# Layer 0 attention: rotary embedding from one projection, its turned half brought by DMA, and splitting work dealt out anew

**Profiler page.** How to read it: one execution, slowest core, us unless ns; L and a number is a source line. 1 busy time by engine, 2 the same in 40 slices (tenths; PEclk the granted TensorE clock), 3 DMA queues, 4 the chain that set the end, 5 groups by cost and what they waited for, 6 DMA issues and landing times. The chain is left out here.

```text
span 2355.8 us, 30254 instructions
## 1 busy us (share of the span) xinstructions
PE 1857.3 (79%) x9058; PEld 893.1 (38%) x9058; DVE 1773.8 (75%) x3815; ACT 1002.6 (43%) x1963; POOL 866.3 (37%) x707
## 2 busy tenths in 40 slices
PE   4989889889555699659996955998556888829997
PEld 2434334333244233422324422334511333427775
DVE  4788888887555687359974667883368999869998
ACT  1334333333242367126991102663155666425553
POOL 3566666666403022130001021221104666534443
PEclk8999999999777799678997977997686988859998
DMA  2000000000001311051100004110011000020000
GB/s 88 3 5 6 3 5 5 3 5 3 28 1 45 108 43 29 12 173 29 42 22 2 1 29 134 43 43 3 19 28 27 0 0 0 0 91 1 0 0 18
DMA packets 71123, 64.53 MB, mean 27 GB/s; under 512 B 20978, under 2 KB 65524, under 8 KB 70356
## 3 DMA queue, kind: packets, MB, share of 16 engines
q1 hardware_dynamic: 70996, 63.00, 8.8%
HBM read 37.27 MB, written 19.92 MB: 24 GB/s over the span
## 5 line engine op out<-in xcount | busy, mean ns | idle before, releaser
L2188 ACT ACTIVATE l0a_core_probs<-bank 128x512 f32<-128x512 f32 x256 | 152.0, 597 | 325.2 <-PE bank L2101 319.3
L538 PE MATMUL bank<-stg_k_st,stg_q_st 48*128 48x512 bf16 (+3 forms) x768 | 171.8, 348 | 53.5 <-PEq L266 48.5
L1503 POOL TENSOR_TENSOR l3scan_hc<-l3scan_state,l3scan_c_sb 128x512 f32<-128x512 f32 x128 | 162.1, 1269 | 81.9 <-DVE l3scan_state L1485 73.2
L554 PE MATMUL bank<-stg_q_st,stg_k_st 64*128 64x512 bf16 (+3 forms) x768 | 166.2, 335 | 24.8 <-ACT l1a_core_probs L610 7.9
L2028 DVE TENSOR_REDUCE l0a_core_rowmax<-bank 128x1 f32<-128x512 f32 x256 | 168.8, 664 | 18.9 <-PE bank L2008 17.3
L1443 PE MATMUL bank<-l3scan_hc,ident 128*128 128x512 f32 x256 | 152.7, 687 | 30.1 <-DVE l3m_zs L1495 21.0
L591 DVE TENSOR_REDUCE l1f_core_rowmax<-bank 128x1 f32<-128x512 f32 x256 | 154.4, 670 | 10.2 <-PE bank L538 10.1
L2218 POOL TENSOR_TENSOR l0a_core_total<-l0a_core_total,l0a_core_probs 128x1024 f32<-128x1024 f32 x64 | 155.1, 2423 | 8.6 <-ACT l0a_core_probs L2188 1.6
L610 ACT ACTIVATE l1f_core_probs<-bank 128x512 f32<-128x512 f32 x256 | 138.0, 602 | 44.7 <-PE bank L554 41.4
L2008 PE MATMUL bank<-l0a_core_k_hi,l0a_core_q_split 128*128 128x512 f32 x256 | 150.2, 595 | 8.1 <-DVE l0a_core_rowmax L2028 5.1
L1485 DVE TENSOR_TENSOR_SCAN l3scan_state<-l3scan_decay,bank 128x512 f32<-128x512 f32 x128 | 153.9, 1207 | 1.5 <-ACT l3scan_decay L1465 1.5
(11 more groups left out here) (498 smaller groups left out, 4308.5 us busy)
## 6 DMA issues: line engine op xcount, KB each, us to landing
l3g_w<-in_l3f_w SPq DMA_DIRECT2D x18, 256.0 KB, 5.8
stg_q_st<-l1a_q_scr SPq DMA_DIRECT2D x32, 96.0 KB, 2.5
stg_k_st<-l1a_k_scr SPq DMA_DIRECT2D x32, 96.0 KB, 2.5
stg_q_st<-l1f_q_scr SPq DMA_DIRECT2D x32, 96.0 KB, 2.5
stg_k_st<-l1f_k_scr SPq DMA_DIRECT2D x32, 96.0 KB, 2.5
stg_q_st<-l2a_q_scr SPq DMA_DIRECT2D x32, 96.0 KB, 2.5
stg_k_st<-l2a_k_scr SPq DMA_DIRECT2D x32, 96.0 KB, 2.5
l3m_bc<-l3dt_part SPq DMA_DIRECT2D x48, 64.0 KB, 2.0
```

The costliest lines, as they stand in the source:

```text
L538: nc.tensor.matmul(bank_of["m", n][:, 0:keys_to(qt)], q_st[g][half(r), j, qt * P:(qt + 1) * P], k_st[g][half(r), j, 0:keys_to(qt)], start= ...
L554: nc.tensor.matmul(bank_of["e", n][:, q_from(kt):SEQ], k_st[g][with_max(r), j, kt * P:(kt + 1) * P], q_st[g][with_max(r), j, q_from(kt):SE ...
L1503: nc.gpsimd.tensor_tensor(hc[n % HC_RING][:, :], state[n % RING][:, :], c_sb[n % RING][:, :], ALU.mult).then_inc(hc_done, 1)
L2188: nc.scalar.activation(probs[p % 2][:, kt, h, :], e_bank[(p + s + (s >= SUM_AT)) % 2][:, :], ACT.Exp, scale=scale).then_inc(exp_done, 1)
```

**Old kernel.**

| | us |
|---|---|
| median of 3 runs | 2359.67 (2358.38 to 2360.65) |
| the profiled execution: time / its span | 2357.7 / 2355.8 |
| whole span: busy PE, DVE, ACT, POOL | 1857.3, 1773.8, 1002.6, 866.3 |
| 80 to 300 us: busy PE, DVE, ACT, POOL | 199.20, 181.72, 81.35, 144.52 |
| 300 to 520 us: busy PE, DVE, ACT, POOL | 200.07, 182.93, 81.44, 144.43 |
| 300 to 520 us: VectorE instructions | 254 |
| granted TensorE clock, 40 to 80, 80 to 300, 300 to 520 us | 0.71, 0.94, 0.93 of full |

**Reference program.**

```python
def _L0_attn_ref(x, Wq, Wk, Wv, Wo):
    H, KV, DH = (16, 4, 64)

    def _rotate_half(t):
        t1, t2 = (t[..., :DH // 2], t[..., DH // 2:])
        return jnp.concatenate([-t2, t1], axis=-1)
    B, L, D = x.shape
    G = H // KV
    q = (x @ Wq).reshape(B, L, H, DH)
    k = (x @ Wk).reshape(B, L, KV, DH)
    v = (x @ Wv).reshape(B, L, KV, DH)
    ...
    q = q * cos + _rotate_half(q) * sin
    k = k * cos + _rotate_half(k) * sin
    qg = q.reshape(B, L, KV, G, DH)
    scale = DH ** (-0.5)
    attn = jnp.einsum('bqkgd,bskd->bkgqs', qg, k) * scale
    attn = jax.nn.softmax(attn, axis=-1)
    out = jnp.einsum('bkgqs,bskd->bqkgd', attn, v).reshape(B, L, H * DH)
    return out @ Wo
```

**Patch.**

- The turned projections go. VectorE multiplies the one projection by cos and by sin out of the same bank (the sin table is loaded with its blocks of 32 rows exchanged), and four DMAs within SBUF exchange the 32-partition blocks of the sin product, into a third buffer; GpSimd adds that one. The turned weights are no longer loaded.
- The high parts of queries and keys are taken by ScalarE, at steps 3 and 4 of a unit, in place of VectorE; the remainder of the keys by GpSimd in place of VectorE.
- GpSimd's order changes: the last sum of a unit (kt = 3) stands at the head of the next unit, then the additions of the rotary embedding, the first sum, the remainders, the second sum.

```diff
--- before.py
+++ after.py
@@ -1834,9 +1834,10 @@
 PAIRS_PER_KV = PAIRS // A_KV
 A_STEPS = 2 * TPS
 Q_SLOTS = 4
-WITH_KEYS = 13
-WITHOUT_KEYS = 11
-SHARED0 = 2 * 4 + 2 + 2 * A_STEPS + 1
+WITH_KEYS = 11
+WITHOUT_KEYS = 10
+SHARED0 = 3 + 2 + 2 * A_STEPS + 1
+SWAP = 32
 PER_SEQ = PAIRS // 2 * (WITH_KEYS + WITHOUT_KEYS)
 LAST = BATCH - 1
 MIDDLE = PAIRS // 2
@@ -1857,8 +1858,8 @@
     with Stage(env, "l0a") as st:
         yT = st.sb("yT", [P, FULL])
         with Stage(env, "l0a_core") as sc:
-            wq, wq_turned = (sc.sb(n, [P, A_HEADS * A_DH]) for n in ("wq", "wq_turned"))
-            wk, wk_turned = (sc.sb(n, [P, A_KV, P]) for n in ("wk", "wk_turned"))
+            wq = sc.sb("wq", [P, A_HEADS * A_DH])
+            wk = sc.sb("wk", [P, A_KV, P])
             wv = sc.sb("wv", [P, A_KV * A_DH])
             wo = sc.sb("wo", [P, PAIRS, D])
             cos, sin = sc.sb("cos", [P, SEQ]), sc.sb("sin", [P, SEQ])
@@ -1870,8 +1871,8 @@
             q_max = [sc.sb(f"q_max{i}", [P, 2, SEQ], F32R) for i in range(Q_SLOTS)]
             k_hi = [sc.sb(f"k_hi{j}", [P, SEQ], F32R) for j in range(A_KV)]
             k_lo = [sc.sb(f"k_lo{j}", [P, 2, SEQ], F32R) for j in range(A_KV)]
-            q_t = [sc.sb(f"q_t{i}", [P, SEQ]) for i in range(2)]
-            k_t = [sc.sb(f"k_t{i}", [P, SEQ]) for i in range(2)]
+            q_t = [sc.sb(f"q_t{i}", [P, SEQ]) for i in range(3)]
+            k_t = [sc.sb(f"k_t{i}", [P, SEQ]) for i in range(3)]
             rowmax = [sc.sb(f"rowmax{i}", [P, A_STEPS]) for i in range(2)]
             m_t = [sc.sb(f"m_t{i}", [A_STEPS, P]) for i in range(2)]
             probs = [sc.sb(f"probs{i}", [P, TPS, 2, SEQ]) for i in range(2)]
@@ -1880,17 +1881,18 @@
             o_n = [sc.sb(f"o_n{i}", [P, SEQ]) for i in range(2)]
             ones = sc.sb("ones", [P, A_DH])
...
             v_staged = [sc.sem(f"v_staged{j}") for j in range(A_KV)]
             m_rows = [sc.sem(f"m_rows{i}") for i in range(Q_SLOTS)]
             e_bank, shared, o_bank, y_bank = bank[0:2], bank[2:5], bank[5:7], bank[7]
             SHARED = len(shared)
             SUM_AT = 3
             PIECES = 4
-            loads = [(wq[:, :], "l0a_wq"), (wq_turned[:, :], "l0a_wq_turned"), (cos[:, :], "l0a_cos"), (sin[:, :], "l0a_sin"),
-                     (wk[:, :, :], "l0a_wk"), (wk_turned[:, :, :], "l0a_wk_turned"), (wv[:, :], "l0a_wv"), (wo[:, :, :], "l0a_wo")]
+            loads = [(wq[:, :], dram["l0a_wq"]), (cos[:, :], dram["l0a_cos"]), (wk[:, :, :], dram["l0a_wk"])]
+            loads += [(sin[SWAP * i:SWAP * (i + 1), :], dram["l0a_sin"][SWAP * (i ^ 1):SWAP * (i ^ 1) + SWAP, :]) for i in range(P // SWAP)]
+            loads += [(wv[:, :], dram["l0a_wv"]), (wo[:, :, :], dram["l0a_wo"])]
             half = (slice(0, A_DH), slice(A_DH, P))
             rest = (half[1], half[0])
             m_row = (slice(A_DH, A_DH + 1), slice(0, 1))
@@ -1900,7 +1902,7 @@
                 @block.sync
                 def _(sp):
                     for dst, src in loads:
-                        sp.dma_start(dst, dram[src]).then_inc(loaded, 16)
+                        sp.dma_start(dst, src).then_inc(loaded, 16)
 
...
                 rope, ahead, turn = at(b, p, 3), at(b, p, 2), at(b, p, 1)
                 out = [("turn", turn, 0)] if is_real(turn) else []
-                q = [("q", rope, i) for i in range(2)] if is_real(rope) else []
-                k = [("k", rope, i) for i in range(2)] if is_real(rope) and keyed(rope) else []
+                q = [("q", rope, 0)] if is_real(rope) else []
+                k = [("k", rope, 0)] if is_real(rope) and keyed(rope) else []
                 m = [("m", ahead, s) for s in range(A_STEPS)] if is_real(ahead) else []
-                return q[0:1] + m[0:1] + q[1:2] + k[0:1] + m[1:2] + k[1:2] + out + m[2:]
+                return q + m[0:1] + k + m[1:2] + out + m[2:]
 
             def first_use(b, p):
 
@@ -1967,7 +1969,7 @@
                     n -= sum((WITHOUT_KEYS, WITH_KEYS)[i % 2] - len(uses(b, i)) for i in range(p))
                 return n, b
 
-            before = [(w, (0, p), i) for p in range(3) for w in "qk" if w == "q" or keyed((0, p)) for i in range(2)]
+            before = [(w, (0, p), 0) for p in range(3) for w in "qk" if w == "q" or keyed((0, p))]
             before += [("m", (0, 0), s) for s in range(A_STEPS)] + [("turn", (0, 0), 0)] + [("m", (0, 1), s) for s in range(A_STEPS)]
 
             def numbered(b, p):
@@ -1997,9 +1999,9 @@
                 out, kv = shared[n[0] % SHARED], p // PAIRS_PER_KV
                 pe.wait_ge(taken, count(n))
                 if what == "q":
-                    mm = nc.tensor.matmul(out[:, :], (wq, wq_turned)[s][:, p * P:(p + 1) * P], env.xT[:, bass.ts(b, SEQ)], start=True, stop=True)
+                    mm = nc.tensor.matmul(out[:, :], wq[:, p * P:(p + 1) * P], env.xT[:, bass.ts(b, SEQ)], start=True, stop=True)
                 elif what == "k":
-                    mm = nc.tensor.matmul(out[:, :], (wk, wk_turned)[s][:, kv, :], env.xT[:, bass.ts(b, SEQ)], start=True, stop=True)
+                    mm = nc.tensor.matmul(out[:, :], wk[:, kv, :], env.xT[:, bass.ts(b, SEQ)], start=True, stop=True)
                 elif what == "m":
                     h, qt = divmod(s, TPS)
                     if s == 0:
@@ -2022,7 +2024,9 @@
                     else:
                         wait_keys(dve, k_added, at(b, p, -PAIRS_PER_KV), 1)
                     dve.wait_ge(put, count(n) + 1)
-                    ins = nc.vector.tensor_tensor((q_t if what == "q" else k_t)[s][:, :], src[:, :], (cos, sin)[s][:, :], ALU.mult)
+                    straight, _, turned = q_t if what == "q" else k_t
+                    nc.vector.tensor_tensor(straight[:, :], src[:, :], cos[:, :], ALU.mult)
+                    ins = nc.vector.tensor_tensor(turned[:, :], src[:, :], sin[:, :], ALU.mult)
                 elif what == "m":
                     dve.wait_ge(put, count(n) + 1)
                     ins = nc.vector.tensor_reduce(rowmax[p % 2][:, s:s + 1], src[:, :], AX.X, ALU.max)
@@ -2041,7 +2045,11 @@
             def pool_rope(pool, unit, listed, what):
 
                 b, p = unit
-                pool.wait_ge(taken, count(use_of(listed, what, 1)) + SHARED)
+                pool.wait_ge(taken, count(use_of(listed, what, 0)) + SHARED)
+                if what == "q":
+                    wait_unit(pool, q_swapped, unit, 64, 64)
+                else:
+                    wait_keys(pool, k_swapped, unit, 64)
                 if what == "q":
                     wait_unit(pool, q_copied, at(b, p, -2), 2, 2)
                     nc.gpsimd.tensor_tensor(q_f[p % 2][:, :], q_t[0][:, :], q_t[1][:, :], ALU.add).then_inc(q_added, 1)
@@ -2049,12 +2057,12 @@
                     wait_keys(pool, k_low, at(b, p, -PAIRS_PER_KV), 2)
                     nc.gpsimd.tensor_tensor(k_f[:, :], k_t[0][:, :], k_t[1][:, :], ALU.add).then_inc(k_added, 1)
 
-            def dve_q_high(dve, unit):
+            def act_q_high(act, unit):
                 b, p = unit
-                wait_unit(dve, q_added, unit, 1, 1)
-                wait_unit(dve, e_ready, at(b, p, -Q_SLOTS), A_STEPS, A_STEPS)
+                wait_unit(act, q_added, unit, 1, 1)
+                wait_unit(act, e_ready, at(b, p, -Q_SLOTS), A_STEPS, A_STEPS)
                 for h in range(2):
-                    nc.vector.tensor_copy(q_split[p % Q_SLOTS][half[h], h, :], q_f[p % 2][half[h], :]).then_inc(q_high, 1)
+                    nc.scalar.copy(q_split[p % Q_SLOTS][half[h], h, :], q_f[p % 2][half[h], :]).then_inc(q_high, 1)
 
             def pool_q_low(pool, unit):
                 b, p = unit
@@ -2072,17 +2080,17 @@
                 for h in range(2):
                     nc.scalar.copy(q_max[p % Q_SLOTS][half[h], h, :], q_split[p % Q_SLOTS][half[h], h, :]).then_inc(q_copied, 1)
 
-            def dve_k_high(dve, unit):
+            def act_k_high(act, unit):
                 b, p = unit
-                wait_keys(dve, k_added, unit, 1)
-                wait_unit(dve, e_ready, at(b, p, PAIRS_PER_KV - 1 - PAIRS), A_STEPS, A_STEPS)
-                nc.vector.tensor_copy(k_hi[p // PAIRS_PER_KV][:, :], k_f[:, :]).then_inc(k_high, 1)
-
-            def dve_k_low(dve, unit):
+                wait_keys(act, k_added, unit, 1)
+                wait_unit(act, e_ready, at(b, p, PAIRS_PER_KV - 1 - PAIRS), A_STEPS, A_STEPS)
+                nc.scalar.copy(k_hi[p // PAIRS_PER_KV][:, :], k_f[:, :]).then_inc(k_high, 1)
+
+            def pool_k_low(pool, unit):
                 kv = unit[1] // PAIRS_PER_KV
-                wait_keys(dve, k_high, unit, 1)
+                wait_keys(pool, k_high, unit, 1)
                 for h in range(2):
-                    nc.vector.tensor_tensor(k_lo[kv][half[h], h, :], k_f[half[h], :], k_hi[kv][half[h], :], ALU.subtract).then_inc(k_low, 1)
+                    nc.gpsimd.tensor_tensor(k_lo[kv][half[h], h, :], k_f[half[h], :], k_hi[kv][half[h], :], ALU.subtract).then_inc(k_low, 1)
 
```

(73 more changed lines are left out.)

**Effect.** The edit saved 0.62% of the run time.

The changed kernel takes 2346.52 us (median of 18 runs, 2336.63 to 2357.34) against 2358.65 us (18 runs, 2356.09 to 2364.11) for the kernel before: ratio 0.9938, 95% interval 0.9926 to 0.995. It is faster by 0.6%, about 12 to 15 us, where 50 were forecast.

A forecast was written before the change was run, and what follows sets the result against it. TensorE and VectorE together were taken to bound the stage. The mean unit falls from 17.8 to 16.35 us, 46 us over 32 units, plus 4 us for the clock: 50 us, giving 2310 us (2278 to 2340, 8 in 10).

The forecast's parts named there:

- 1.3 us per unit saved on TensorE: TensorE, every unit: one query projection (about 0.87 us) and half a key projection (0.43 us) fewer, on average.
- a stall behind VectorE's key remainders removed: Units with keys: VectorE's two remainders last 4.43 us, TensorE stands 3.33 us; the change takes them off VectorE.
- a new but shorter stall on GpSimd: Units with keys: GpSimd's additions, sums and remainders form a new chain, such a unit falling from about 19.2 to 17.7 us.
- 4 us for a higher clock: TensorE's clock rises once the long stall is gone: 4 us added to the 46 us over 32 units.
- The chain: GpSimd in units with keys: key addition to 9.6, first sum to 12.0, query remainder to 14.6 us, then late denominator.
- late denominator: End of a unit with keys: the denominator comes late and costs about another microsecond.
- The exchange: Start of a unit with keys: query products ready about 3 us in, four transfers estimated at 3 us, keys at 8.3 us.
- The last exponential of such a unit: ScalarE, unit with keys: its step 6 query copy waits for GpSimd's remainder; last exponential starts near 16 instead of 14 us.
- one short interval of 16.3 us: Unit without key remainder before the change, 16.3 us from one profile interval; forecast to fall to 15.0 us.
- ScalarE's waits in program order: Rival: transfers take 5 us, ScalarE waits at steps 3, 4, 6; 1.8 us per unit, about 2368 us; slower: chance 0.05.
- The prologue: Ahead of the stage's first unit: fewer weights to load and more latency about cancel.

**Why the prediction was too hopeful.**

The prediction was 2310 us (range 2278 to 2340) from 2359.67, by way of 1.3 us per unit saved on TensorE, a stall behind VectorE's key remainders removed, a new but shorter stall on GpSimd, and 4 us for a higher clock. Measured were 2346.5 us against 2358.65: faster, as forecast, but by 12 us in place of 50, and outside the range.

An interval below is the time from one denominator matmul to the next, one per unit; this matmul needs the last of the sums in which GpSimd adds up a unit's exponentials. They alternate: the long one ends with the denominator of a unit that also prepares keys, the short one with that of a unit without.

**The main cause of the measured outcome.** The change moved the stall of the units with keys from VectorE to GpSimd at nearly full size: TensorE had stood 3.33 us there, and now stands up to 3.30 us. GpSimd got the key remainder (2.6 us) and a wait for the DMA exchange, in exactly the unit that had most work already. Its first sum starts 5.9 us into the long interval, after the exchanged keys have landed and been added, and from there to the end of the last sum it works 13.1 us almost without a gap: together the 19.1 us that the interval takes. With the key remainder alone moved into the following unit, the kernel took 2288.2 us, 58 us less than the changed one; nothing was taken away, only GpSimd's work was spread. With the exchange alone left out the first sum starts 2.7 us into the interval, the row behind it stays at 13.1 us, and the kernel took 2287.3 us. With both edits it took 2265.0 us.

**The chain was named rightly, its size was not: this is the step that failed.** I wrote down the order key addition, first sum, query remainder, key remainder, late denominator, priced the late denominator at "about another microsecond" and put a unit with keys at 17.7 us. Measured were 3.30 us of TensorE standing, and 19.5 us on average for the interval that ends with its denominator (20.0 before). The terms that were too small:

- The exchange. I allowed 3 us from the products to the last landing; measured were 4.0 us from the first issue to GpSimd's start, since SyncE issues the four transfers one after the other in 2.46 us, and one takes 2.0 us to land. I had the keys at 8.3 us into the unit; they were there 9.6 us after the unit's first score matmul, and about a microsecond later still in five of the 13 long intervals.
- The row behind it. With my own durations, 2.4, 2.6, 2.6 and 4.9 us, it makes 12.5 us, but the prediction does not add it up to the last sum. It measured 13.1 us.
- The last exponential of such a unit. I had it at 16 us into the unit; it came at 17.4 us, after ScalarE had stood 3.29 us for the query remainder.

The starting point was off as well. I took one short interval of 16.3 us for all of them and so put the long one at 19.2 us; on average they were 15.8 and 20.0 us. The short one was forecast at 15.0 us and stayed at 15.8. So of the 2.6 us that were missing per two units, 1.8 lie in the long interval and 0.8 in the short one.

**The clock gave nothing.** I added 4 us for a higher clock once the long stall is gone. The stall was not gone, and from 80 to 520 us the granted clock was 0.93 to 0.94 both before and after. After one wait of 3.30 us the granted clock of the next interval was 0.83 and its first matmuls took 1.98 us where they take 1.08 us at full clock; after the others of 3.1 to 3.3 us it was 0.83 to 0.91. At a full clock such a short interval took 14.19 us, less than the 15.0 that I had forecast; with the lower clock 15.5 to 16.8 us, and the average of 15.8 us is what it was before the change. With the remainder moved both intervals ran at a granted clock of 1.00. So a stall on this path is paid twice, once standing and once at the lower clock. A granted 0.83 is a mix of TensorE's two levels: the 1.98 us matmuls at its head ran near 1.2 GHz, the 1.08 us ones at 2.4 GHz.

**The saved projections were sized about right.** I counted 1.3 us per unit, 42 us. With each projection issued twice, the changed kernel took 2381.8 us, 35 us more. All of it fell in the short interval (18.2 us on average against 15.8), in which TensorE is busy throughout; the long one, where TensorE waits for GpSimd, did not grow (19.0 against 19.5). I first believed that much of this saving was hidden; the run showed that it is not. So the balance is: about 35 us gained by fewer projections, about 20 us lost by the rest of the change (that kernel is 0.86% slower than the one before).

**VectorE's remainders were dear because of what ran beside them.** I took 4.43 us for two key remainders as their price. With only these two put back on VectorE the kernel took 2306.0 us, faster than the changed one by 40 us, and there they took 2.38 us. Before, they ran beside two of GpSimd's sums of 2.4 to 2.6 us each; there, they ran beside its two query remainders of 1.3 to 1.6 us each. The page "SBUF — State Buffer" of the Trainium skill, section "SBUF: two separate sides", says that VectorE operations with two SBUF inputs and GpSimd operations that read SBUF exclude each other for a whole instruction at the port pair that they share. The durations here agree with it; no run isolated the port, and none shows what the two cost with GpSimd idle. By these durations the old placement became half as dear once GpSimd's new order had put a shorter instruction beside it; the new order on the old kernel was not run alone.

**The order of the sums was right.** With GpSimd's old order the kernel took 2357.2 us, 12 us more by the ratios to the kernel before; ScalarE waited less for the query remainder (10.2 against 39.1 us between 100 and 520 us) and TensorE waited more for the sum (67.6 against 31.7 us). ScalarE's waits in program order, which I named as the strongest way to a slower kernel, were there and made TensorE stand too (1.34 us in the long interval from 292 to 311 us), but GpSimd's row in that interval has no gap that they could lengthen, so they did not set its length.

**The prologue**, the stage's work ahead of its first unit, I had called even. The first denominator matmul starts at 78.8 us, before at 82.9 us: 4 us gained.

**What stays open.** The changed kernel spreads over 21 us from run to run, the one before over 8 us; in its runs the mean granted clock lies between 0.860 and 0.867, and the fastest ones have 0.865 to 0.867. Why it varies was not tried. Why the exchanged keys came about a microsecond later in five of the long intervals is not known. The high parts were not put back on VectorE alone, so what ScalarE's share of the change costs or gains is not known by itself. The 1.6 us for which TensorE still waits with the remainder moved, with and without the exchange, are GpSimd's row once more: 13.1 us from a first sum that starts 2.7 us into the interval, as soon as an exponential is done. No run shortened it.

**What to carry to other kernels.**

Before work is moved to an engine that looks idle on average, write out its row in the unit that is already fullest, with the waits at its head, down to the instruction that another engine waits for; GpSimd's 37% busy over the span hid an engine that, given the extra work, had no gap in the unit that mattered. If only every second unit is full, give the work to the other one: that was worth more here (58 us) than the change itself (12 us). A transfer that is split in four costs its landing and the issue of the others before it: 4.0 us here where one landed in 2.0 us.

**What the hardware showed that I had not expected.**

- A pair of VectorE subtractions with two SBUF inputs took 4.43 us beside two GpSimd sums of 128x1024 and 2.38 us beside two GpSimd subtractions of 64x512, with nothing changed in itself. GpSimd's pair of query remainders took 2.95 us beside it, and 2.61 us without.
- Issuing DMAs took SyncE about 0.6 us each (2.46 us for four), so the last of four in a row started about 1.8 us after the first. A 64 KB transfer landed in 2.0 us. The page "DMA: Bandwidth & Descriptors" of the Trainium skill, section "Anatomy of one DMA — SWDGE (gpsimd) path", states a fixed cost of about 2.0 us whatever the size, for transfers issued by GpSimd, and on top of it a part that grows with the bytes; the row here, issued by SyncE, shows 2.0 us in all.
- With waits of 1.6 us per two units (the remainder moved) the granted clock was 0.99 to 1.00 from 80 to 520 us. With waits of 2.5 us (the exchange left out) it was 0.95 to 0.97. With waits of up to 3.3 us (the changed kernel) it was 0.93 to 0.94, and 0.83 to 0.91 over the short interval behind a wait of 3.1 to 3.3 us; behind waits of 1.7, 1.8 and 2.2 us it was 1.00, 0.89 and 0.84.
